# Second-half prefix sums: five of seven blocks as three rounded passes, with the splits shared out over ScalarE, VectorE and GpSimd

## What was changed

Blocks 2 to 6 of the second half's prefix sums are computed as high x low + low x high + high x high of fp32r parts, instead of as float32 matmuls; blocks 0 and 1 stay. ScalarE rounds tables 2 to 6 (from PSUM) and x blocks 2 to 6, VectorE subtracts to get the tables' low parts, GpSimd subtracts to get x's low parts (two before its drive sum, three behind the first half of the ew1 split). The drive sum of q = 1 goes from GpSimd to VectorE; `x_in + ln_b` on GpSimd goes behind the second half's prefix sums. The ew1 split on VectorE is cut in two: experts 0 to 3 ahead of `enter(0)`, 4 to 7 ahead of `enter(1)`. ScalarE rounds ew1 ahead of its two negations. The loads are reordered: the second half's xprev and ew1 come earlier. The new tensors `x_high` and `tableT_low`, `x_low` lie over memory that is used at other times.

```diff
+        def rounded_view(name, *shape):
+            with nc.sbuf_tensor(name, list(shape), F32R) as view:
+                return view
...
         rpow = sb("rpow", P, P)
+        tableT_low = rounded_view("tableT_low", P, NCH, 2, P)
         table = sb("table", P, NCH, 2, P)
         tableT = sb("tableT", P, NCH, 2, D)
+        tableT_high = sb("tableT_high", P, NCH, 2, D, dtype=F32R)
         tsum = sb("tsum", P, 2)
...
         xT = sb("xT", P, 2, HT)
+        x_low = rounded_view("x_low", P, 2, NCH, HT)[:, 1]
         xprev = sb("xprev", P, 2, NCH, HT)
+        x_high = rounded_view("x_high", P, NCH, HT)
         l2_high = sb("l2_high", P, 2, HT, dtype=F32R)
         l2_low = sb("l2_low", P, 2, HT, dtype=F32R)
+        z = sb("z", P, NS, D)
+        outT2 = sb("outT2", P, 2, HT)
         x_in = sb("x_in", P, NS, D)
...
         post = sb("post", P, 2, 4, HALF, P)
-        outT2 = sb("outT2", P, 2, HT)
-        z = sb("z", P, NS, D)
         st = sb("st", P, 4, NS, 6)
...
+        table_high_done, table_low_done = sem("table_high_done"), sem("table_low_done")
+        x_high_done, x_low_done = sem("x_high_done"), sem("x_low_done")
...
+        def sum_drive(engine, q):
+            r = [by_seq(rot[:, q, n, :]) for n in range(4)]
+            engine.tensor_tensor(drive[:, q, 0], r[0], r[1], ALU.add)
+            engine.tensor_tensor(drive[:, q, 1], r[2], r[3], ALU.subtract).then_inc(drive_done, 1)
         @block.sync
...
                 sp.dma_start(xprev[:, 0, j, :], xprev_d[0, j]).then_inc(xprev_loaded[0][j], 16)
+            for j in range(NCH):
+                sp.dma_start(xprev[:, 1, j, :], xprev_d[1, j]).then_inc(xprev_loaded[1][j], 16)
             sp.dma_start(win[:, 2:5, :], win_d[:, 2:5, :]).then_inc(wrest_loaded, 16)
+            sp.dma_start(ew1[:], ew1_d).then_inc(ew1_loaded, 16)
             sp.dma_start(mixw[:], mixw_d).then_inc(mix_loaded, 16)
             sp.dma_start(x_in[:], x_d).then_inc(x_loaded, 16)
-            for j in range(NCH):
-                sp.dma_start(xprev[:, 1, j, :], xprev_d[1, j]).then_inc(xprev_loaded[1][j], 16)
             sp.dma_start(attw[:], attw_d).then_inc(att_loaded, 16)
-            sp.dma_start(ew1[:], ew1_d).then_inc(ew1_loaded, 16)
             sp.dma_start(ew2[:], ew2_d).then_inc(ew2_loaded, 16)
...
-            def sum_drive(q):
-                pool.wait_ge(rot_done, q + 1)
-                r = [by_seq(rot[:, q, n, :]) for n in range(4)]
-                g.tensor_tensor(drive[:, q, 0], r[0], r[1], ALU.add)
-                g.tensor_tensor(drive[:, q, 1], r[2], r[3], ALU.subtract).then_inc(drive_done, 1)
+            def split_x(j):
+                pool.wait_ge(x_high_done, j - 1)
+                g.tensor_tensor(x_low[:, j, :], xprev[:, 1, j, :], x_high[:, j, :].bitcast(F32), ALU.subtract).then_inc(x_low_done, 1)
             def sum_xb():
+                pool.wait_ge(prefix_ps, 2)
                 pool.wait_ge(x_loaded, 16)
...
-            sum_drive(0)
-            sum_drive(1)
+            pool.wait_ge(bias_ready, 1)
+            split_x(2)
+            split_x(3)
+            pool.wait_ge(rot_done, 1)
+            sum_drive(g, 0)
+            pool.wait_ge(ew1_low_done, 1)
+            for j in range(4, NCH):
+                split_x(j)
             sum_xb()
...
-            def split_ew1():
+            def split_ew1(first, last):
                 dve.wait_ge(ew1_high_done, 1)
-                v.scalar_tensor_tensor(ew1_low[:], ew1[:], vec("l2w"), ew1_high[:].bitcast(F32), ALU.mult, ALU.subtract).then_inc(ew1_low_done, 1)
+                e = slice(first, last)
+                v.scalar_tensor_tensor(ew1_low[:, e], ew1[:, e], vec("l2w"), ew1_high[:, e].bitcast(F32), ALU.mult, ALU.subtract).then_inc(ew1_low_done, 1)
+            def split_tables(first, last):
+                dve.wait_ge(table_high_done, last - 2)
+                j = slice(first, last)
+                v.tensor_tensor(tableT_low[:, j], tableT[:, j], tableT_high[:, j].bitcast(F32), ALU.subtract).then_inc(table_low_done, 1)
...
             enter_bias(0)
+            split_tables(2, NCH - 1)
+            dve.wait_ge(rot_done, 2)
+            sum_drive(v, 1)
+            split_tables(NCH - 1, NCH)
+            split_ew1(0, 4)
             enter(0)
...
             enter_bias(1)
-            split_ew1()
+            split_ew1(4, NE)
             enter(1)
...
+            def round_table(j):
+                a.activation(tableT_high[:, j].rearrange("p m d -> p (m d)"), table_bank[j % 2][:, 0:2 * P], ACT.Copy).then_inc(table_high_done, 1)
+            def round_x(j):
+                act.wait_ge(xprev_loaded[1][j], 16)
+                a.activation(x_high[:, j, :], xprev[:, 1, j, :], ACT.Copy).then_inc(x_high_done, 1)
...
-            def round_ew1():
-                act.wait_ge(ew1_loaded, 16)
-                a.activation(ew1_high[:], ew1[:], ACT.Copy, scale=vec("l2w")).then_inc(ew1_high_done, 1)
-                act.wait_ge(att_loaded, 16)
-                a.activation(router_scaled[:], router_w, ACT.Copy, scale=vec("l2w")).then_inc(router_done, 1)
             act.wait_ge(quarter_ready, 1)
...
                 copy_table(j)
+                if j >= 2:
+                    round_table(j)
+                    round_x(j)
+            act.wait_ge(ew1_loaded, 16)
+            a.activation(ew1_high[:], ew1[:], ACT.Copy, scale=vec("l2w")).then_inc(ew1_high_done, 1)
             act.wait_ge(wrest_loaded, 16)
...
             preload(1, ACT.Gelu)
-            round_ew1()
+            act.wait_ge(att_loaded, 16)
+            a.activation(router_scaled[:], router_w, ACT.Copy, scale=vec("l2w")).then_inc(router_done, 1)
             act.wait_ge(bias_ready, 1)
...
                     pe.wait_ge(tableT_done, j - 1)
+                if j >= 4:
+                    pe.wait_ge(table_high_done, j - 3)
                 bk = table_bank[j % 2]
...
                 pe.wait_ge(tableT_done, NCH if q else j + 1)
+                if q:
+                    pe.wait_ge(table_high_done, NCH - 2)
                 for part in range(2):
                     last = t.matmul(bank[q][part], tableT[:, j, part, :], xprev[:, q, j, :], start=(j == 0), stop=(j == NCH - 1))
+                if j == NCH - 1:
+                    last.then_inc(prefix_ps, 1)
+            def prefix_by_parts(j):
+                pe.wait_ge(x_low_done, j - 1)
+                pe.wait_ge(table_high_done, NCH - 2)
+                pe.wait_ge(table_low_done, 2 if j == NCH - 1 else 1)
+                for part in range(2):
+                    th, tl = tableT_high[:, j, part, :], tableT_low[:, j, part, :]
+                    t.matmul(bank[1][part], th, x_low[:, j, :], start=False, stop=False)
+                    t.matmul(bank[1][part], tl, x_high[:, j, :], start=False, stop=False)
+                    last = t.matmul(bank[1][part], th, x_high[:, j, :], start=False, stop=(j == NCH - 1))
                 if j == NCH - 1:
...
                     pe.wait_ge(l2T_done, 2 * q + 2)
+                if q == 0:
+                    pe.wait_ge(ew1_low_done, 1 + e // 4)
                 for f in range(NF):
...
             for j in range(NCH):
-                prefix(1, j)
+                if j < 2:
+                    prefix(1, j)
+                else:
+                    prefix_by_parts(j)
             mix_skip(0)
```

## The program it belongs to

```python
# x: (8, 1024, 128) float32
def lru(x):                                   # linear recurrence along t
    u = einsum('btd,edh->ebth', x, W_in) + b_in
    in_r, in_i, o = u
    lam = exp(complex(-nu, theta))            # one complex factor per channel
    h[t] = lam * h[t-1] + gamma * complex(in_r[t], in_i[t])
    out = h.real @ W_mid[0] - h.imag @ W_mid[1] + b_mid[0] - b_mid[1] + o
    y = gelu(out @ w1 + w1_b) @ w2 + w2_b + out
    return layernorm(y) * ln_g + ln_b
def ffn(x):                                   # attention over 8, then 8 experts, top 2
    h = x + attention(layernorm(x)) @ proj
    l2 = layernorm(h)
    gate = top2(softmax(l2 @ router))
    return h + sum_e gate_e * (gelu(l2 @ w1_e) @ w2_e)
x = layernorm(x + lru(x))
x = layernorm(x + ffn(x))
```

## Where the time went without the edit

| | us |
|---|---|
| time, median of 3 (range) | 144.59 (144.09 to 144.64) |
| the profiled execution's own time | 144.55 |
| its span in the profile, slowest core (all cores) | 142.6 (141.0 to 142.6) |
| mean granted TensorE clock, share of full, all cores | 0.971 to 0.994 |
| busy: TensorE / VectorE / ScalarE / GpSimd | 123.8 / 103.5 / 64.8 / 51.5 |
| prefix matmuls (L1023), 56 records | 15.5 to 40.9 |
| GpSimd sums into drive (L303, L304), 4 of 1.30 each | 22.39 to 27.56 |
| GpSimd x_in + ln_b (L310), 2.39 | 27.48 to 29.87 |
| ScalarE activation of 128x512 float32 (L831) | 0.69 each |
| VectorE product of 128x512 float32 in SBUF (L547) | 0.65 each |
| VectorE, idle for TensorE before the second half's statistics (L552, 56.39) | 1.18 |

### Profiler output for the unedited kernel

How to read it: one execution, slowest core, us unless ns; L and a number is a source line. 1 busy time by engine, 2 the same in 40 slices (tenths; PEclk the granted TensorE clock), 3 DMA queues, 4 the chain that set the end, 5 groups by cost and what they waited for, 6 DMA issues and landing times. The chain is left out here.

```text
span 142.6 us, 2045 instructions; the slowest of 8 cores (141.0 to 142.6 us)
## 1 busy us (share of the span) xinstructions
PE 123.8 (87%) x646; PEld 90.5 (63%) x646; DVE 103.5 (73%) x356; ACT 64.8 (45%) x141; POOL 51.5 (36%) x58
## 2 busy tenths in 40 slices
PE   0099999999999979596989999999999999999910
PEld 0044544444444728394779799999787999999900
DVE  2899999089989996998999989934178981014492
ACT  4004212840002228577654776646973466664300
POOL 7000007930000024454996069933810073330032
PEclk9999999999999999999999999999999999999995
DMA  4979999700000000000000000000000011000002
GB/s 61 249 273 335 301 316 337 299 14 5 0 0 0 0 0 2 0 0 0 5 2 0 0 0 5 0 0 0 2 0 7 0 37 37 0 5 0 0 0 74
DMA packets 4186, 8.43 MB, mean 59 GB/s; under 512 B 464, under 2 KB 1616, under 8 KB 3920
## 3 DMA queue, kind: packets, MB, share of 16 engines
q1 hardware_dynamic: 4176, 8.31, 18.6%
HBM read 7.78 MB, written 0.52 MB: 58 GB/s over the span
## 5 line engine op out<-in xcount | busy, mean ns | idle before, releaser
L1167 PEld LDWEIGHTS rest<-ew,xprev 128*128 128x128 f32 x240 | 28.9, 192 | 1.7 <-issue 0.7
L1167 PE MATMUL rest<-ew,xprev 128*128 128x128 f32 x240 | 29.3, 275 | 0.3 <-ACT post L917 0.3
L1023 PE MATMUL sums<-xprev,tableT 128*128 128x512 f32 x56 | 25.1, 594 | 0.0
L926 ACT ACTIVATE xprev<-sums,hidden_bias 128x512 f32<-128x512 f32 x30 | 20.0, 700 | 8.6 <-PE sums L1149 8.6
L717 DVE SCALAR_TENSOR_TENSOR z<-rest,gates,z 128x128 f32<-128x128 f32 x28 | 8.0, 343 | 17.2 <-PE rest L1167 13.9
L314 POOL TENSOR_TENSOR rs<-var_eps,minus_half 128x4 f32<-128x4 f32 x8 | 8.1, 1012 | 28.7 <-DVE var_eps L565 28.7
L1023 PEld LDWEIGHTS sums<-xprev,tableT 128*128 128x128 f32 x56 | 10.2, 190 | 10.6 <-issue 10.5
L342 POOL TENSOR_TENSOR z<-z,post 128x512 f32<-128x512 f32 x8 | 10.2, 1272 | 9.8 <-ACT post L917 9.5
L1147 PE MATMUL sums<-l_high,ew_low 128*128 128x512 f32 x30 | 13.1, 438 | 0.0
L1005 PE MATMUL rest<-xT,win 128*128 128x512 f32 x8 | 6.6, 1007 | 7.2 <-DMA xT<-xT_dram 7.2
L1149 PE MATMUL sums<-l_high,ew_high 128*128 128x512 f32 x30 | 11.8, 394 | 0.0
(11 more groups left out here) (208 smaller groups left out, 243.7 us busy)
## 6 DMA issues: line engine op xcount, KB each, us to landing
xprev<-xprev_dram SPq DMA_DIRECT2D x14, 256.0 KB, 8.8
ew<-ew_dram SPq DMA_DIRECT2D x2, 1024.0 KB, 15.3
xT<-xT_dram SPq DMA_DIRECT2D x2, 256.0 KB, 5.7
x_in<-x_dram SPq DMA_DIRECT2D x1, 512.0 KB, 9.7
mixw<-mixw_dram SPq DMA_DIRECT2D x1, 384.0 KB, 8.7
out<-z SPq DMA_DIRECT2D x3, 128.0 KB, 1.8
win<-win_dram SPq DMA_DIRECT2D x1, 192.0 KB, 7.3
attw<-attw_dram SPq DMA_DIRECT2D x1, 164.0 KB, 11.6
```

The costliest lines, as they stand in the source:

```text
L926: a.activation(hT[:, q, e % 2, f, :], h_bank(q, e, f), ACT.Gelu_apprx_tanh, bias=hidden_bias[:, m:m + 1]).then_inc(hT_done, 1)
L1023: last = t.matmul(bank[q][part], tableT[:, j, part, :], xprev[:, q, j, :], start=(j == 0), stop=(j == NCH - 1))
L1167: last = t.matmul(moe_bank(q, e, n)[:, cols(n)], hT[:, q, e % 2, f, cols(n)], ew2[:, e, f, :], start=(f == 0), stop=(f == NF - 1))
```

## A guess before measuring

Around the change TensorE and VectorE were taken to run nearly without a gap, with VectorE then ending last. From 144.59 us, 0.5 was subtracted to give 144.1 us, range 143.2 to 145.1.

## On the chip

Run time went up by 3.6%.

| | before | changed |
|---|---|---|
| time, median of 6 (us) | 144.62 (144.09 to 144.65, and one of 156.13) | 150.26 (149.48 to 150.96) |
| ratio to the kernel before, 95% interval | | 1.036 (1.033 to 1.040) |
| spans of the profiled execution by core (us) | 141.0 to 142.6 | 140.7 to 147.9 |
| mean granted TensorE clock by core | 0.971 to 0.994 | 0.939 to 0.991 |

The kernel became 3.6% slower. The profiled execution took 149.69 us. The page of the changed kernel: span, busy time, and the granted clock in 40 slices, followed by the clock line of the page of before.

The account below looks back on a forecast made before the run.

Parts of the forecast that it names:

- TensorE's gain: Second half's prefix sums: twenty float32 records (8.6 us) become thirty rounded passes (6.9 us), 1.6 to 1.7 us less.
- What of it reaches the path: Second half's entry on VectorE: starts near 40.4 instead of 40.92, so about 0.5 of TensorE's 1.6 us reaches the path.
- VectorE and the final chain shift as a block: From the attention's start, VectorE and the final TensorE chain were to move together, by the 0.5 us gained.
- GpSimd beside VectorE: Ahead of the first half's entry: GpSimd traffic or ScalarE's queue delays it to 31.7, giving about 145.6 us; slower overall 0.12.
- the 30.2 forecast: First half's entry on VectorE: expected to start near 30.2 instead of 29.01, 1.2 us later.

## Afterwards

### Why the prediction was wrong

The prediction was 144.1 us, half a microsecond better; the kernel took 150.26 against 144.62. The main cause is the clock: the change leaves TensorE idle for 1.6 to 1.9 us instead of 0.6 just ahead of the attention's first transposes, and then its granted clock falls from 1.00 to 0.50 (1.2 GHz) for 14 us on four of the eight cores of the profiled execution; the time is that of the slowest core. Controls in both directions show it. The kernel fills part of that idle time with matmuls whose results nobody uses (fillers). With eleven more of them, six ahead of the transposes and five ahead of the second half's mixer, and nothing else changed, the changed kernel took 1.007 (1.002 to 1.011) of the kernel before. With five more ahead of the transposes, and with GpSimd's sum of x_in and ln_b moved to where it delays nobody, the changed kernel, rounded passes included, took 0.990 (0.987 to 0.992) of the kernel before; with the sum moved and without these fillers it took 1.028 by the medians. And the kernel before with five fillers fewer, nothing else changed, took 1.023 by the medians. Each of these ratios is against the kernel before on the same chip. Over all eight profiled executions, 28 cores idled 1.5 to 1.9 us at that place: between 56 and 80 us ten of them ran 13.5 to 17.2 us at half clock, four under 4 us, fourteen not at all. The other 36 cores idled 0.73 us or less: none ran long at half clock, ten under 4 us.

- **TensorE's gain: right.** Twenty float32 records of 0.43 us were to become thirty rounded passes of 0.23, saving 1.6 to 1.7 us. The passes follow each other at 0.23 us.
- **What of it reaches the path: mis-sized, and read from the wrong core.** The prediction said that the second half's entry (VectorE folding the finished prefix sums into the scan) would move from 40.92 to 40.4 us. 40.92 was that of the slowest core; on the other seven it stood at 39.30 to 39.99 already. After the change it stands at 39.24 and 39.28 on the two cores where GpSimd did not hold VectorE up (fourth point), and VectorE's own work is what ends last. So seven cores had 0.7 us to gain at most, and three of them next to nothing. With the sum moved and the prefix sums put back in float32, the entry was at 39.32 to 39.37 on six cores, and the kernel took 0.999 (0.995 to 1.003) of the kernel before: the passes' own saving is worth 0.1 us at that entry. The two cores end at 140.7 and 140.8 us, against 141.0 to 142.6 before: there the forecast's direction holds.
- **"VectorE and the final chain shift as a block": this step failed.** The order of work was kept, but not the clock. The transposes start 17.45 to 17.48 us behind the second half's entry, before and after, as VectorE and ScalarE set them. TensorE's own work ahead of them ends 0.9 to 1.2 us sooner behind that entry. What TensorE had saved became idle time in the one place where it is followed by a fall of the clock. The fillers of the next stage then follow each other at 0.86 instead of 0.45 us. In the profiled execution the cores on which VectorE was held up took 142.9 us at full clock, 144.5 with under 4 us at half clock, and 147.7 to 147.9 with 14 us of it: the long stretch costs 4.9 us.
- **GpSimd beside VectorE: the rival was named, at another place and too small.** The prediction feared GpSimd's traffic ahead of the first half's entry, with 145.6 us. GpSimd's five differences (x minus its rounded part) were in time, and that entry came at 29.0 to 29.2, ahead of the 30.2 forecast, since ScalarE's roundings fitted into its idle time. Against the 29.01 of the slowest core before that is no loss; on cores 0 to 2 the entry had been at 27.4 to 27.6, and what was lost there came back ahead of the second half's entry, where half of the ew1 split (1.1 us) was already done and a wait of 0.57 us for TensorE was gone. The collision is at the second bias step: GpSimd's sum of x_in and ln_b was tied to the end of the prefix sums, which the rounded passes had moved to 37.5 us, just ahead of that step. The prediction had no term for that sum at its new place. On six of eight cores the step took 2.3 us instead of 0.17, and the second half's entry came 2.1 us later, the difference between 142.9 and 140.8 us of span. The Trainium skill, "SBUF — State Buffer", section "Who interferes with whom", says that a VectorE instruction with two SBUF inputs contends with a GpSimd instruction that reads SBUF, that the ports they share are an exclusive lock, and that the order of issue decides who is blocked. The traces agree in both orders: 2.32 us for the bias step where GpSimd came first, 3.18 instead of 2.38 for GpSimd's sum where VectorE came first; and beside instructions that read their sums from PSUM neither was held (0.54 and 2.35 us).
- **The held step is not what the loss of clock needs.** With GpSimd's sum moved away and no bias step held, the time was still 1.028 by the medians. Put into the kernel before, the held step by itself costs 1.036 (1.027 to 1.044): there it opens the same idle time of 1.86 us and brings the half clock.

Adding up the slowest cores of the two profiled executions: 142.6 us, less 1.8 for the core at 140.8, plus 2.1 for the held step, plus 4.9 for the half clock, is 147.8; measured 147.9. The terms are differences between these spans, so that they meet is no test of the cause. The 1.8 us compare two different cores: core 3, late before for the late entry at 40.92, with one of the two that were not held.

What stays open is which core falls, and how much the change would gain if it cost no clock: the 0.990 has five more fillers in it, and the kernel before was not run with them. Core 7, with the same 1.86 us idle, kept its clock throughout. The Trainium skill, "TensorE: Matmul & The Clock Gate", Part 1, says that the gate goes by how busy the engine has been lately and that its window runs free of the kernel, so that the number of slow matmuls at the start of one kernel varies from run to run. The traces agree in that the same idle time was followed by a fall on four cores for long, on one for under 4 us, and on one not at all; the phase itself is in no trace.

### What to carry to other kernels

An engine that gets faster where another one ends last gains nothing, it only waits longer, and for TensorE the place of that wait matters: after a change, look at its idle time ahead of each stage and at the granted clock of every core behind it, and size the fillers anew. Read the path from all cores, since the slowest one before may owe its place to something that the others do not have. When a GpSimd operation is tied to an event that a change moves, look at which VectorE instructions it will now meet: a tiny one with both inputs in SBUF can be held for all of it.

### What the runs showed of the hardware

- Idle time of 1.5 to 1.9 us on TensorE, with idle times of 0.8 and 0.9 us close before and behind it, was followed by a long stretch at 0.50 of the clock on 10 of 28 cores; 0.73 us or less in the same place on none of 36. The stretches came in two sizes, under 4 us and 13.5 to 17.2 us. The price is paid in the stage behind the idle time, 4.9 us for 14 us at half clock. Idle time of 1.5 us ahead of the second half's mixer, 12 us earlier on the six held cores of the changed kernel, was followed by no fall within the 12 us.
- The step of eight elements per partition took 2.32 us where a GpSimd operation of 2.38 us had started 0.09 us before it.
- In the experiments' profiles TensorE also ran at 0.81 of the clock on several cores at other times, for example from 24 to 36 us on cores 6 and 7 with the float32 sums, and the kernel before was slower in those two runs (146.76 and 148.21 against 144.62 us); that the one comes from the other was not tried. The Trainium skill, "TensorE: Matmul & The Clock Gate", section "Seeing it yourself", describes a limiter that takes the whole die to 13/16 of the clock, 0.81, once a third core of it runs dense matmuls. The value agrees; that the whole die is taken down is not what this profile shows, as cores 4 and 5 of the same die stood at 1.00 from 24 to 36 us.
